# All eight pairs turned through DMA, the second normalisation on GpSimd, weights prepared in other steps, output tiles on VectorE alone

**Trace summary.** How to read it: one execution, slowest core, us unless ns; L and a number is a source line. 1 busy time by engine, 2 the same in 40 slices (tenths; PEclk the granted TensorE clock), 3 DMA queues, 4 the chain that set the end, 5 groups by cost and what they waited for, 6 DMA issues and landing times.

```text
span 109.9 us, 2453 instructions
## 1 busy us (share of the span) xinstructions
PE 103.5 (94%) x689; PEld 93.4 (85%) x689; DVE 89.7 (82%) x289; ACT 84.6 (77%) x321; POOL 56.8 (52%) x125
## 2 busy tenths in 40 slices
PE   6889999999999999999999999999999999999950
PEld 6868799999999999999997769999999999988940
DVE  0588997689989899999989989999999993736271
ACT  5533769899999999998989999877676767676540
POOL 4265456675867778544326108782424242424680
PEclk9999999999999999999999999999999999999999
DMA  1899600306733050300000034323535353202053
GB/s 54 244 341 380 246 3 7 88 11 87 271 12 92 1 95 4 70 25 3 6 0 0 0 118 158 98 108 95 191 98 194 101 191 95 96 5 91 15 173 111
DMA packets 10991, 10.93 MB, mean 99 GB/s; under 512 B 1505, under 2 KB 9057, under 8 KB 10977
## 3 DMA queue, kind: packets, MB, share of 16 engines
q1 hardware_dynamic: 10688, 10.50, 31.7%
q10 hardware_dynamic: 288, 0.26, 0.7%
HBM read 7.08 MB, written 3.68 MB: 98 GB/s over the span
## 4 chain that ended last, share of the span: by engine, by line
PE 79%; DVE 7%; POOL 3%; DMA 3%; ACT 3%; issue 1%; SPq 1%; POOLq 0%
PE bank_o L1148 11%; PE bank_p L1203 9%; PE bank_o L1203 7%; PE bank_q L1105 7%; PE bank_k L1124 6%; PE bank_v L1111 6%; PE bank_s L1124 6%; PE bank_p L1137 6%; PE bank_q L1185 5%; PE bank_k L1185 5%; PE bank_v L1185 5%; PE bank_s L1185 4%; DMA x_sb<-in_L_attn_x 3%; POOL rs_y L480 2%; DVE xn L894 2%; PE bank_t L1094 2%
## 5 line engine op out<-in xcount | busy, mean ns | idle before, releaser
L462 POOL TENSOR_TENSOR rstd_all<-var_all,minus_half 128x4 f32<-128x4 f32 (+1 forms) x24 | 22.6, 942 | 7.7 <-ACT square_o L534 3.9
L1148 PE MATMUL bank_o<-cv,pT 128*128 128x129 f32 x128 | 17.9, 282 | 0.0
L1148 PEld LDWEIGHTS bank_o<-cv,pT 128*128 128x128 f32 x128 | 15.5, 191 | 0.7 <-ACT pT L572 0.7
L545 ACT ACTIVATE square_x<-x_sb,neg_mean 128x128 f32<-128x128 f32 x32 | 12.6, 402 | 0.5 <-DVE x_sb L852 0.5
L1203 PEld LDWEIGHTS bank_o<-wdT,hid 128*128 128x128 f32 x96 | 11.8, 192 | 0.6
L572 ACT ACTIVATE pT<-bank_p 128x512 f32<-128x512 f32 x16 | 9.6, 597 | 3.1 <-PE bank_p L1137 3.0
L1203 PE MATMUL bank_o<-wdT,hid 128*128 128x128 f32 x96 | 11.8, 275 | 0.0
L483 POOL TENSOR_TENSOR y_out<-y_out,x_sb 128x256 f32<-128x256 f32 x6 | 4.4, 729 | 13.8 <-ACT y_out L615 13.8
L1203 PEld LDWEIGHTS bank_p<-wdT,hid 128*128 128x128 f32 x84 | 10.5, 191 | 0.6
L923 DVE SCALAR_TENSOR_TENSOR hid<-silu_g,bank_s 128x512 f32<-128x512 f32 x12 | 8.1, 678 | 3.3 <-ACT silu_g L624 3.2
L923 DVE SCALAR_TENSOR_TENSOR hid<-silu_g,bank_k 128x512 f32<-128x512 f32 x12 | 8.2, 684 | 3.1 <-ACT silu_g L624 3.1
(11 more groups left out here) (131 smaller groups left out, 277.4 us busy)
## 6 DMA issues: line engine op xcount, KB each, us to landing
x_sb<-in_L_attn_x SPq DMA_DIRECT2D x3, 512.0 KB, 6.5
xn_rows<-xn_blocks SPq DMA_DIRECT2D x6, 256.0 KB, 2.0
xn2T_all<-xn_rows SPq DMA_DIRECT2D x6, 256.0 KB, 2.7
out_x<-y_out SPq DMA_DIRECT2D x6, 256.0 KB, 2.1
rstd_bc<-rstd_rows SPq DMA_DIRECT2D x5, 256.0 KB, 3.8
xT_sb<-in_L_attn_xT SPq DMA_DIRECT2D x2, 512.0 KB, 6.6
wguT_int<-in_L_ffn_w_gate_upT SPq DMA_DIRECT2D x1, 384.0 KB, 7.8
out_x<-y_out SPq DMA_DIRECT2D x3, 128.0 KB, 2.0
```

The costliest lines, as they stand in the source:

```text
L462: nc.gpsimd.tensor_tensor(rstd, var, minus_half[:, 0:var.shape[1]], ALU.pow).then_inc(rstd_ready, 1)
L545: last = nc.scalar.activation(square_x[:, u, j:j + 1], x1_sb[:, t, :], ACT.Square, bias=neg_mean[:, t], accum_out=ssq_x[:, u, j:j + 1])
L1148: last = nc.tensor.matmul(bank_o[u][:, j * (D + 1):(j + 1) * (D + 1)], pT[:, u, t, j * P:(j + 1) * P], cv[:, u, t, 1:D + 2], start=(t == 0 ...
```

**Timings so far.**

| | before |
|---|---|
| time, median of 3 | 111.92 us |
| the profiled execution, its time / its span | 111.74 us / 109.9 us |
| TensorE busy (matmul) | 103.5 us, 94% of the span |
| VectorE busy | 89.7 us, 82% |
| ScalarE busy | 84.6 us, 77% |
| GpSimd busy | 56.8 us, 52% |
| TensorE clock granted | full in all 40 slices |

**Computes.**

```python
x = x + layernorm(attention(layernorm(x), Wq, bq, Wk, bk, Wv, bv))
x = x + layernorm(ffn(layernorm(x), w_gate, w_up, w_down))

def attention(x):                 # one head of 128
    Q, K, V = x @ Wq.T + bq, x @ Wk.T + bk, x @ Wv.T + bv
    return softmax(Q @ K.T / sqrt(128)) @ V

def ffn(x):                       # hidden size 384, weights are integers / 127
    return (silu(x @ wg.T) * (x @ wu.T)) @ wd.T
```

**Change tried.** All eight pairs now go through the block transposes and the DMA turn, with four landing slots instead of two. TensorE's transposes of pairs 0 and 1 are gone. `normalise2` moves from VectorE to GpSimd: two tiles after each attention step from step 8 on, and four tiles ahead of each feed-forward step. The casts of the integer weights on GpSimd move from steps 3, 5 and 7 to 1, 2 and 6, and VectorE's weight steps from 8 to 12 to 2, 3, 4, 5 and 7. VectorE makes all four output tiles of each pair. At the seam the last attention step's transposed probabilities are copied by VectorE instead of ScalarE, and the gate and up products of the second chunk are issued on both sides of TensorE's last transposes of the probabilities; ScalarE's early load of the table is not called by hand any more.

```diff
-    TURNED = 2
+    TURN_SLOTS = 4
-        W_STEPS = [NB - 8 + n for n in range(5)]
+        W_STEPS = [2, 3, 4, 5, 7]
...
             def turn_blocks(m, u):
-                sp.wait_ge(blocks_ready, m - TURNED + 1)
+                sp.wait_ge(blocks_ready, m + 1)
...
-            turn_blocks(2, 0)
-            turn_blocks(3, 1)
+            for m in range(6):
+                turn_blocks(m, m % 2)
             for m in range(NM):
-                if m + 4 < NM:
-                    turn_blocks(m + 4, m % 2)
                 store(m, m % 2)
+                if m + 6 < NM:
+                    turn_blocks(m + 6, m % 2)
...
+            def normalise2(m, tiles_of_step=range(FK)):     # GpSimd
+                if not runs(m, NM):
+                    return
+                if 0 in tiles_of_step:
+                    pool.wait_ge(x1_done, (m + 1) * GB + FREE)
+                    pool.wait_ge(ln2_ready, (m + 1) * GB)
+                    if m >= 3:
+                        pool.wait_ge(blocks_ready, m - 2)
+                for k in tiles_of_step:
+                    t = m * FK + k
+                    last = nc.gpsimd.tensor_scalar(xn2[:, m % 3, k], x1_sb[:, t], neg_mean[:, t:t + 1], rstd2[:, t:t + 1],
+                                                   ALU.add, ALU.mult)
+                if FK - 1 in tiles_of_step:
+                    last.then_inc(xn2_ready, 1)
...
-                if added_tiles(m):
-                    pool.wait_ge(y_scaled, m + 1)
-                    nc.gpsimd.tensor_tensor(y_out[:, m % 3, J:FK], ...)
-            def cast_ffn_weight(i):
-                if i in (3, 5):
+            def after_step_a(i):
+                if i in (1, 2):
...
+                m, half = divmod(i - 8, 2)
+                if m >= 0 and i < A_END + 3:
+                    normalise2(m, range(half * J, (half + 1) * J))
...
-            def scale_y(m, u):                              # ScalarE
...
             def seam():                                     # ScalarE
+                pT_out(A_END - 1, 0)
                 mean_squares(A_END - 2, 1)
-                pT_out(A_END - 1, 0)
                 exponentials(A_END, 1)
-                nc.scalar.activation(table_load[:, 1:2], minus_half[:, 0:1], ACT.Silu)
-                pT_out(A_END, 1)
                 silu_chunk(0, 0, 0)
...
             def step_a(i, u):                               # VectorE
+                if i in (A_END - 5, A_END - 3):
+                    transpose_blocks((i - A_END + 5) // 2, (i - A_END + 5) // 2)
...
             def step_b(m, u):                               # VectorE
-                normalise2(m + 2, u)
-                transpose_blocks(m + 2, u)
                 hidden_chunk(m, 0, u, (u * HC + 0) % 2)
                 hidden_chunk(m, 1, u, (u * HC + 1) % 2)
                 xn2T_lo_out(m + 1, 1 - u)
                 residual2(m - 2, u)
                 hidden_chunk(m, 2, u, (u * HC + 2) % 2)
+                transpose_blocks(m + 3, 1 - u)
...
             def seam():                                     # VectorE
-                normalise2(1, 1)
+                transpose_blocks(2, 0)
                 residual1(A_END - 2, 1)
-                normalise2(2, 0)
-                transpose_blocks(2, 0)
+                last_pT_out()
                 hidden_chunk(0, 0, 0, 0)
...
-            def transpose_xn2(m, u):                        # TensorE
...
             def seam_b(exact_hi):                           # TensorE
...
+                pe.wait_ge(cv_ready, NB)
+                gate_up(0, 1, 0, 1, exact_hi, banks=(0,))
                 transpose_probs(A_END, 1)
-                pe.wait_ge(cv_ready, NB)
-                gate_up(0, 1, 0, 1, exact_hi)
-                transpose_xn2(1, 1)
+                gate_up(0, 1, 0, 1, exact_hi, banks=(1,))
                 attend(A_END, 1)
```

More of the change, by code:

```diff
@@ L122, in sandwich_block @@
         xn2_blocks = sb("xn2_blocks", [P, 2, D // Q, FK, Q])
-        xn2T_all = sb("xn2T_all", [D, 2, FT])
+        xn2T_all = sb("xn2T_all", [D, TURN_SLOTS, FT])
         xn2T = [sb("xn2T_hi", [D, 2, FT], F32R), sb("xn2T_lo", [D, 2, FT], F32R)]
@@ L208, in sandwich_block @@
         xn2_ready = sem("xn2_ready")
-        xn2_turned_ready = sem("xn2_turned_ready")
         first_tile_ready = sem("first_tile_ready")
@@ L212, in sandwich_block @@
         blocks_stored = sem("blocks_stored")
[L213 to L216, removed]
+        xn2T_landed = [sem(f"xn2T_landed{n}") for n in range(TURN_SLOTS)]
         xn2T_hi = sem("xn2T_hi")
@@ L230, in sandwich_block @@
         FREE = 2
-        W_STEPS = [NB - 8 + n for n in range(5)]
+        W_STEPS = [2, 3, 4, 5, 7]
         A_END = NB - 1
-        assert W_STEPS[-1] == A_END - 3 and A_END % 2
+        assert A_END % 2
         def run_phase_a(eng, step_a, first, after=None):
@@ L288, in halves @@
             return [range(0, FK)]
-        def added_tiles(m):
-            return range(J, FK) if m < NM - 2 else range(0)
         def parts_before(m):
@@ L298, in xn2T_source @@
         def xn2T_source(m, u):
-            if m < TURNED:
-                return bank_t[:]
-            return xn2T_all[:, u].rearrange("d (b k e) -> d k b e", b=P // Q, k=FK)
+            return xn2T_all[:, m % TURN_SLOTS].rearrange("d (b k e) -> d k b e", b=P // Q, k=FK)
         def xn2T_split(n, m, u):
-            if m < TURNED:
-                return xn2T[n][:, u]
             return xn2T[n][:, u].rearrange("d (k b e) -> d k b e", b=P // Q, k=FK)
@@ L358, in turn_blocks @@
             def turn_blocks(m, u):
-                sp.wait_ge(blocks_ready, m - TURNED + 1)
-                rows = xn2_rows[m - TURNED]
+                sp.wait_ge(blocks_ready, m + 1)
+                rows = xn2_rows[m]
                 sp.dma_start(rows, xn2_blocks[:, u].rearrange("p c k e -> p (c k e)")).then_inc(blocks_stored, 16)
[L363 to L367, removed]
+                sp.wait_ge(blocks_stored, (m + 1) * 16)
+                if m >= TURN_SLOTS:
+                    sp.wait_ge(xn2T_ready, m - TURN_SLOTS + 1)
+                sp.dma_start(xn2T_all[:, m % TURN_SLOTS].rearrange("d (b f) -> d b f", b=P // Q),
+                             rows.rearrange("(b q) (c f) -> (q c) b f", b=P // Q, c=D // Q)).then_inc(xn2T_landed[m % TURN_SLOTS], 16)
             def store(m, u):
-                if added_tiles(m):
-                    sp.wait_ge(y_added, m + 1)
                 for n, part in enumerate(halves(m)):
@@ L467, in step_a @@
                     nc.gpsimd.tensor_copy(rstd2[:, tiles(i - 3)], rstd_all[:, v, LN2]).then_inc(ln2_ready, 1)
+            def normalise2(m, tiles_of_step=range(FK)):
[12 more added lines that the diff above has]
+                    last.then_inc(xn2_ready, 1)
             def step_b(m, u):
+                normalise2(m + 3)
                 m = m - 2
@@ L480, in step_b @@
                     nc.gpsimd.tensor_tensor(rs_y[:, u, at], ve_y[:, u, at], minus_half[:, at], ALU.pow).then_inc(rs_y_ready, 1)
-                if added_tiles(m):
-                    pool.wait_ge(y_scaled, m + 1)
-                    nc.gpsimd.tensor_tensor(y_out[:, m % 3, J:FK], y_out[:, m % 3, J:FK], x1_sb[:, m * FK + J:(m + 1) * FK],
-                                            ALU.add).then_inc(y_added, 1)
-            def cast_ffn_weight(i):
-                if i in (3, 5):
+            def after_step_a(i):
+                if i in (1, 2):
                     pool.wait_ge(wgu_loaded, 16)
-                    nc.gpsimd.tensor_copy(wguT[0][:, i // 5], wguT_int[:, i // 5]).then_inc(w_hi, 1)
-                if i == 7:
+                    nc.gpsimd.tensor_copy(wguT[0][:, i - 1], wguT_int[:, i - 1]).then_inc(w_hi, 1)
+                if i == 6:
                     pool.wait_ge(wd_loaded, 16)
                     nc.gpsimd.tensor_copy(wdT_f[:], wdT_int[:]).then_inc(wd_cast, 1)
-            run_phase_a(pool, step_a, -5, after=cast_ffn_weight)
+                m, half = divmod(i - 8, 2)
+                if m >= 0 and i < A_END + 3:
+                    normalise2(m, range(half * J, (half + 1) * J))
+            run_phase_a(pool, step_a, -5, after=after_step_a)
             for i in range(A_END - 2, A_END + 4):
@@ L501, in _ @@
                                             ALU.subtract).then_inc(wd_ready, 1)
+                after_step_a(i)
             run_phase_b(pool, step_b)
@@ L598, in xn2T_hi_out @@
                     return
[L599 to L602, removed]
+                act.wait_ge(xn2T_landed[m % TURN_SLOTS], (m // TURN_SLOTS + 1) * 16)
                 if not isinstance(m, int) or m >= 2:
@@ L605, in xn2T_hi_out @@
                 nc.scalar.activation(xn2T_split(0, m, u), xn2T_source(m, u), ACT.Copy).then_inc(xn2T_hi, 1)
-            def scale_y(m, u):
[L609 to L616, removed]
             def silu_chunk(m, c, par):
@@ L646, in step_b @@
                 silu_chunk(m, 2, (u * HC + 2) % 2)
-                scale_y(m - 2, u)
             def seam():
@@ L876, in step_a, with last_pT_out @@
```

(29 more changed lines are left out.)

**Forecast.** TensorE was taken to bound the kernel nearly everywhere, except at the seam between attention and feed-forward and in the last few microseconds. Sum: 111.9 - 0.9 - 0.4 - 0.25 + 0.2 = 110.6 us, range 109.6 to 111.6.

**Outcome.** Run time went up by 2.7%.

| | before | after |
|---|---|---|
| time, median | 111.88 us | 115.11 us |
| ratio to before, 95% interval | | 1.0271 (1.0248 to 1.0294) |
| the profiled execution, its time / its span | 111.74 / 109.9 us | 114.64 / 112.8 us |
| TensorE busy (matmul) | 103.5 us | 103.0 us |
| VectorE busy | 89.7 us | 84.8 us |

The kernel became 2.7% slower, though TensorE, VectorE and ScalarE all have less to do.

A forecast was written before the change was run, and what follows sets the result against it.

The forecast's parts named there:

- TensorE sheds 0.9 us of transposes: First two pairs: their turns, four transposes each, leave TensorE; 0.45 us a pair on the chain, so 0.9 us gained.
- the seam another 0.4 us: Between attention and feed-forward: normalisations (1.17 us a pair) leave VectorE; ScalarE ends almost as late, so only 0.4 us gained.
- the early weight steps cost 0.2 us: Attention steps 2 to 5: weight steps of about 0.54 us each bring VectorE to almost 100%; 0.2 us charged.
- The DMA turn of the first pairs lands some 3 us before it is needed: First pairs: their turn by DMA was to land some 3 us before it is needed.
- The tail gives 0.25 us: Tail: without GpSimd's 0.72 us addition ahead of the last variances, its last power starts about 0.25 us sooner.
- GpSimd needs 0.4 us a tile: Attention steps: two tiles a step add 0.8 us to GpSimd's 1.9 us in a 3.15 us step, which fits.
- In the feed-forward phase VectorE gets lighter: Feed-forward phase: VectorE has less work, but TensorE is full there, so no gain was counted.
- The rival: Last six attention steps: 1 us GpSimd tiles stretch steps to 3.9 us, TensorE waits, near 114 us; slower overall 0.14.

**Why the prediction was wrong.**

The main cause is the place of the second normalisation in GpSimd's queue. GpSimd worked through its instructions in the order in which they are written, so work with time to spare held up work that TensorE was waiting for: the power for the first output (the step that raises its variances to -1/2) had its input at 72.77 us and began at 76.70 us, behind tiles of later pairs. Two waits of TensorE, 1.42 and 1.91 us, both for a `hid` product (the hidden rows, made by VectorE) that stood behind an instruction waiting for GpSimd, cost more than all that the change gained. With the same work on GpSimd only put in another order (the output's power ahead of the tiles, the tiles of the attention steps one step earlier) the ratio to before fell from 1.0271 to 1.0019. With the normalisation back on VectorE and all else as changed it was 0.9993.

The prediction said 110.6 us, range 109.6 to 111.6, and 0.79 for faster. Point by point:

- **TensorE sheds 0.9 us of transposes, and the seam another 0.4 us; the early weight steps cost 0.2 us.** The cost was right, the gain smaller: 0.8 us of the 1.1 were there, and were lost after that. TensorE's first product with the down weights begins at 65.70 us instead of 66.60, of which 0.1 us is input that landed sooner. Its products of attended values (`bank_o`), 0.10 us ahead of those of the kernel before at 20.57 us, are 0.06 us behind at 52.24 us, so the steps with the weight work lost 0.16 us, though TensorE is shown as busy for all of 20 to 50 us. From there to the first down product it takes 13.46 us instead of 14.42, so transposes and seam gave 0.96 us together and not 1.3. One of the removed groups of transposes (61.48 us in the kernel before) stood just ahead of the last `bank_o` product, and in after that product waits 0.33 us for its probabilities.
- **The DMA turn of the first pairs lands some 3 us before it is needed.** This held as far as the rows show: the load of pair 0 was issued at 49.19 us, such loads took 2.8 us to landing (median), and ScalarE first read it at 55.56 us.
- **The tail gives 0.25 us, since an addition of GpSimd stands ahead of the last powers.** The term was mis-sized: it gave 0.01 us. From the start of the last TensorE group to the start of the last output tile it was 2.27 us before (105.04 to 107.31) and 2.26 us after (108.01 to 110.27). In the kernel before, the chain did run through the addition, to a power of GpSimd that ended at 105.26 us; VectorE's variance `ve_y`, which the last powers need, came behind it. But `ve_y` also needs ScalarE's squares, which ended at 105.20 us, 0.10 us ahead of it, and in after it begins 0.10 us behind the same squares, with GpSimd idle. Two paths ended together, so taking one out freed nothing. Before, then after:

```profile
104.57 0.69 POOL L480 TENSOR_TENSOR rs_y<-ve_y,minus_half 128x2 f32<-128x2 f32 x1
105.00 0.20 ACT L634 ACTIVATION_READ_ACCUMULATOR square_y<-bank_o 128x1 f32 x1
105.30 0.17 DVE L934 TENSOR_SCALAR ve_y<-ms_y 128x2 f32<-128x2 f32 x1 [0.33 <-POOL rs_y L480]
```

```profile
107.96 0.20 ACT L624 ACTIVATION_READ_ACCUMULATOR square_y<-bank_o 128x1 f32 x1
108.26 0.17 DVE L909 TENSOR_SCALAR ve_y<-ms_y 128x2 f32<-128x2 f32 x1 [1.90 <-ACT square_y L624]
```

- **GpSimd needs 0.4 us a tile, so 0.8 us on top of 1.9 in a step of 3.15 us, which fits.** The size was near (447 ns as a median, 491 as a mean), and in the attention steps it did fit: GpSimd was 90% busy from 40 to 50 us and TensorE full. **The step that failed: nothing was charged for these tiles, since a share of busy time in the steady steps was taken as the answer for the seam too.** In their place the runs showed the two waits of 1.42 and 1.91 us. From 64.7 to 77.7 us GpSimd's queue has four powers of 1.01 us, the last tiles of pair 3, all of pairs 4 and 5, and only then the first output power; and just ahead of that stretch it stands idle for 2.63 us, waiting for ScalarE with tiles ready to be done behind that wait. The four tiles ahead of each feed-forward step's power had no term in the prediction at all.
- **In the feed-forward phase VectorE gets lighter, TensorE is full, so nothing follows.** Half right. From the first down product of pair 2 on, a pair takes 5.46 us on TensorE in both kernels. But VectorE was lighter only by handing work to an engine on which it then waited: 2.65 and 2.46 us, where in the kernel before it made these tiles itself.
- **The rival, a tile of 1 us that starves the attention steps, 114 us.** The time of the rival came nearly true, by coincidence; its mechanism did not: the tiles were fast, and TensorE did not wait from 40 to 57 us.

Moving the block transposes alone behind the `hid` product (114.96 us, against 114.92) shows how the two waits hang together. TensorE began the second half of its first down product 1.5 us sooner (68.12 against 69.66 us), and lost it again: new waits of 0.28 and 0.73 us came up, the second for a `hid` behind the block transposes of pair 4, and the wait behind the first output power still was 1.99 us, because GpSimd worked almost without a break until that power.

With GpSimd's work put in the other order, TensorE still takes 0.65 us longer than in the kernel before from its first to its last product with the down weights (39.09 against 38.44 us). Most of it, 0.52 us, lies at one place: TensorE waits for the `hid` that stands behind the output tiles of pair 0, and these wait 0.9 us for GpSimd's power. With the normalisation on VectorE the same four output tiles stand ahead of the same `hid`, and TensorE does not wait there. So the four tiles alone do not make this wait; it takes the late power, and there the amount of GpSimd's work counts beside its order.

That the change gains nothing even with the normalisation on VectorE fits what that run shows: VectorE, with 1.1 us for the tiles and 0.71 us for the transposes in two attention steps and at the seam, delays TensorE there (waits of 0.63 and 0.23 us), and the first product with the down weights begins at 66.63 us, as before (0.1 us of it is input that landed later). So what TensorE shed was paid back ahead of that mark.

**What to carry to other kernels.**

When work moves to an idle engine, do not ask whether it fits in the engine's free share; write down what stands behind it in that engine's queue at each stage, and what those instructions release. Work with slack goes behind the work that another engine waits for, and ahead of any wait that it doesn't need itself. And where the chain of waits runs through an instruction, look what else the step behind it needs and when that ended: taking the instruction out gains no more than the difference, which was next to nothing in the tail here.

**What the runs showed of the hardware.**

The GpSimd tiles did not take the same time everywhere: 442 ns at least, 447 as a median, 973 at most. Two groups of four in after, from the timeline of GpSimd, and what VectorE did meanwhile, from its timeline:

```profile
74.27 2.19 POOL L466 TENSOR_SCALAR xn<-x_sb,neg_mean,rstd 128x128 f32<-128x128 f32 x4
...
77.70 1.73 POOL L466 TENSOR_SCALAR xn<-x_sb,neg_mean,rstd 128x128 f32<-128x128 f32 x4
```

```profile
74.60 0.68 DVE L888 TENSOR_TENSOR xn2T_lo<-xn2T_all,xn2T_hi 128x512 fp32r<-128x512 f32 x1
...
77.74 1.13 DVE L925 SCALAR_TENSOR_TENSOR y_out<-bank_p,rs_y,x_sb 128x128 f32<-128x128 f32 x4 [2.46 <-POOL rs_y L483]
```

Beside VectorE's subtraction (`xn2T_lo`), whose two inputs both lie in SBUF, four tiles took 2.19 us; beside its output tiles, of which one input is in PSUM, 1.73 us. With GpSimd's work in the other order, the first output power, at 73.25 us, met the same subtraction and took 1.33 us instead of 1.01. It goes the other way too: in the kernel before, VectorE's normalisation of a pair took 1.55 us beside GpSimd's addition of 0.73 us, and 1.11 us without it (timeline of VectorE in the kernel before; the additions began at 75.80 and 80.90 us):

```profile
70.60 1.11 DVE L894 TENSOR_SCALAR xn<-x_sb,neg_mean,rstd 128x128 f32<-128x128 f32 x4
75.57 1.55 DVE L894 TENSOR_SCALAR xn<-x_sb,neg_mean,rstd 128x128 f32<-128x128 f32 x4
```

A cast of the weights that the change moved on GpSimd shows it too, and there it sat on the way to TensorE. It ran from 20.03 to 20.53 us beside VectorE's `neg_max`, which took 0.46 us instead of 0.14; ScalarE then waited 0.22 us for VectorE, and most of the 0.16 us that TensorE lost in the steps with the weight work was lost at its next `bank_o` product (3.21 us behind the one before it, instead of 3.08). That the one led to the other is read from these times; no run moved the cast alone. Before, then after:

```profile
20.20 0.14 DVE L825 TENSOR_TENSOR neg_max<-neg_part,cv 128x2 f32<-128x2 f32 x1
```

```profile
20.03 0.50 POOL L489 CAST wguT_hi<-wguT_int 128x384 fp32r<-128x384 int32 x1
20.09 0.46 DVE L812 TENSOR_TENSOR neg_max<-neg_part,cv 128x2 f32<-128x2 f32 x1
```

The Trainium skill describes such contention in "SBUF — State Buffer", section "Who interferes with whom": a VectorE instruction with two inputs in SBUF contends with a GpSimd instruction that reads SBUF, and one with at most one input there and outside the two-port modes does not. The trace agrees, with 2.19 against 1.73 us. VectorE's normalisation, which slowed down too, has one input of tiles in SBUF; whether it ran in a two-port mode no run here shows. In this change the effect is small, some 0.45 us in the power's queue against 3.3 us of waits.
